# A projected bias formed by weighted sums on VectorE and one product with a column of ones

### What does this kernel compute?

```python
def _L2_cond_ref(x, subject_id, weight, bias):
    W = weight[subject_id]
    b = bias[subject_id]
    y = jnp.einsum('bnh,boh->bno', x, W) + b[:, None, :]
    return y

def _L3_cond_ref(hidden, profile_ids, down_w, down_b, up_w, up_b, ln_g, ln_b):
    Wd = down_w[profile_ids]              # 512 x 128
    bd = down_b[profile_ids][:, None]
    ...
    z = jax.nn.relu(jnp.einsum('bsh,bhk->bsk', hidden, Wd) + bd)
    y = hidden + jnp.einsum('bsk,bkh->bsh', z, Wu) + bu
    ...
x = x + _L0_cond_ref(...)                 # diffusion
x = x + _L1_cond_ref(...)                 # pooling
x = x + _L2_cond_ref(x, itok_B_0_7, L2_cond_weight, L2_cond_bias)
x = x + _L3_cond_ref(x, itok_B_0_6, ...)  # adapter
```

### What was edited?

A new tile down_b (128 x 128) holds the sum over the four blocks of wd, each weighted per partition with its column of the linear bias; VectorE makes it in four operations, each of which waits for the one before (`weigh_down`), right behind `add_identity`. TensorE then sums its partitions with one product with a column of ones, in place of the four products. (The diff also wraps the loading of tokens in a helper, with the same loads.)

```diff
--- before.py
+++ after.py
@@ -135,6 +135,7 @@
         b_col = sb("b_col", [P, KD])
         bd_col = sb("bd_col", [P, 1])
         bz = sb("bz", [P, 1])
+        down_b = sb("down_b", [P, P])
         g_row = sb("g_row", [P, 2, D])
         start_row = sb("start_row", [P, 2, D])
         rest_row = sb("rest_row", [P, 2, D])
@@ -259,6 +260,7 @@
         vh_ready = sem("vh_ready")
         vl_ready = sem("vl_ready")
         bz_ps = sem("bz_ps")
+        down_b_made = sem("down_b_made")
         bz_ready = sem("bz_ready")
         wt_ps = sem("wt_ps")
         wth_ready = sem("wth_ready")
@@ -778,9 +784,8 @@
                         ins = mm(pair_a[:, blk(hb)], wn[:, ob, blk(hb)], wd[:, ob, :],
                                  start=ob == 0, stop=ob == KD - 1)
                 ins.then_inc(v_ps, 1)
-                for ob in range(KD):
-                    ins = mm(BZ, wd[:, ob, :], b_col[:, ob:ob + 1], start=ob == 0, stop=ob == KD - 1)
-                ins.then_inc(bz_ps, 1)
+                pe.wait_ge(down_b_made, KD * n + KD)
+                mm(BZ, down_b[:, :], ones[:, 0:1], start=True, stop=True).then_inc(bz_ps, 1)
 
             def block_sums(n):
 
@@ -1438,6 +1443,16 @@
                 ident_all = ident[:, :].rearrange("p (o h) -> p o h", o=1).to_broadcast([P, KD, P])
                 dve.tensor_tensor(w_diagonal, w_diagonal, ident_all, ALU.add).then_inc(wn_ready, 1)
 
+            def weigh_down(n):
+
+                dve.wait_ge(wt_loaded, 64 * n + 64)
+                wait_past(dve, bz_ps, n)
+                dve.tensor_scalar(down_b[:, :], wd[:, 0, :], b_col[:, 0:1], None, ALU.mult).then_inc(down_b_made, 1)
+                for ob in range(1, KD):
+                    dve.wait_ge(down_b_made, KD * n + ob)
+                    dve.scalar_tensor_tensor(out=down_b[:, :], in0=wd[:, ob, :], scalar=b_col[:, ob:ob + 1],
+                                             in1=down_b[:, :], op0=ALU.mult, op1=ALU.add).then_inc(down_b_made, 1)
+
             def mask_scores(n, h):
 
                 if h == 0:
@@ -1622,6 +1637,7 @@
                 first_diffuse(0, 2)
                 first_diffuse(0, 3)
                 add_identity(0)
+                weigh_down(0)
                 mask_scores(0, 0)
                 mask_scores(0, 1)
 
@@ -1675,6 +1691,7 @@
                 moments(0, 0)
                 subtract_mean(0, 0, 0)
                 add_identity(1)
+                weigh_down(1)
                 keep_x3(0, 1)
                 mask_scores(1, 0)
                 mask_scores(1, 1)
@@ -1759,6 +1776,7 @@
                 subtract_mean(n, q, 0)
                 if m is not None:
                     add_identity(m)
+                    weigh_down(m)
                 rest_z(n, 1)
                 if m is not None:
                     mask_scores(m, 0)
```

More of the change, by code:

```diff
@@ L378, in load_tokens, with load_next_tokens @@
                 tokens[n] = (token(itok_B_0_7, n, NSUB), token(itok_B_0_6, n, NPROF), token(itok_B_0_2, n, 3))
+            def load_next_tokens(n):
+                if n < B:
+                    load_tokens(n)
             def load_rows(n):
@@ L466, in first @@
                 load_next(1, 3)
-                load_tokens(2)
+                load_next_tokens(2)
             def steady(b, n, m, q):
@@ L479, in steady @@
                     load_next(m, 3)
-                    if m + 1 < B:
-                        load_tokens(m + 1)
+                    load_next_tokens(m + 1)
             def last():
```

### What does the profiler show before the change?

One profiled execution on the slowest core, in us unless ns is written; L12 is line 12 of the kernel. 1 busy time (PEld: TensorE's weight loads), 2 busy tenths in 40 slices (PEclk: granted clock), 3 DMA queues, 4 the chain that ended last, 5 costly groups with the idle time before them and its releaser, 6 DMA issues.

```text
span 553.6 us, 8994 instructions
## 1 busy us (share of the span) xinstructions
PE 530.6 (96%) x2838; PEld 417.1 (75%) x2838; DVE 467.9 (85%) x1164; ACT 312.3 (56%) x545; POOL 311.0 (56%) x283
## 2 busy tenths in 40 slices
PE   8996789999999999999999999999999999999995
PEld 3565576988688876888778885888778886888783
DVE  6548795999799997999889996999979998787677
ACT  5644663477635774576654775367655676335520
POOL 5156713597266944598275962589355872246241
PEclk9997999999999999999999999999999999999999
DMA  7974665585997579973898659965998847422563
GB/s 249 312 191 76 180 219 171 109 175 103 282 308 163 114 190 318 261 140 102 260 317 189 143 142 313 269 141 106 236 331 194 171 98 212 58 58 57 115 90 120
DMA packets 63942, 100.83 MB, mean 182 GB/s; under 512 B 10894, under 2 KB 16526, under 8 KB 63895
## 3 DMA queue, kind: packets, MB, share of 16 engines
q0 software_dynamic: 16544, 29.90, 33.0%
q1 hardware_dynamic: 38096, 53.54, 30.2%
q10 hardware_dynamic: 9254, 16.81, 8.0%
HBM read 67.43 MB, written 31.98 MB: 180 GB/s over the span
## 4 chain that ended last, share of the span: by engine, by line
PE 84%; DVE 7%; ACT 4%; issue 3%; POOL 1%; DMA 1%; ACTq 0%; DVEq 0%
PE y L697 37%; PE front_ps L755 10%; PE front_ps L836 8%; PE front_ps L697 6%; PE front_ps L778 5%; PE front_ps L711 4%; PE front_ps L763 3%; PE front_ps L769 2%; PE front_ps L800 2%; DVE x2f L1555 2%; ACT zh L1140 2%; DVE pn L1509 1%; PE front_ps L810 1%; PE front_ps L782 1%; PE y L737 1%
## 5 line engine op out<-in xcount | busy, mean ns | idle before, releaser
L583 POOL TENSOR_TENSOR norm<-norm 128x1 f32<-128x1 f32 x64 | 51.3, 801 | 150.5 <-DVE norm L1582 149.7
L697 PE MATMUL y<-wth,x2h 128*128 128x512 f32 x256 | 104.0, 406 | 0.0
L697 PE MATMUL y<-wth,x2l 128*128 128x512 f32 x256 | 100.2, 392 | 0.0
L697 PE MATMUL y<-wtl,x2h 128*128 128x512 f32 x256 | 100.0, 391 | 0.0
L601 POOL TENSOR_TENSOR x2l<-x2f,x2h 128x1024 fp32r<-128x1024 f32 x32 | 76.8, 2400 | 14.6 <-ACT x2h L1017 14.4
L564 POOL TENSOR_TENSOR xd<-xn 128x1024 f32<-128x1024 f32 x28 | 54.7, 1954 | 44.2 <-DVE x L1428 22.7
L1555 DVE SCALAR_TENSOR_TENSOR x2f<-alb,small,front_ps 128x128 f32<-128x128 f32 x256 | 70.7, 344 | 1.7 <-POOL x2l L601 0.4
L836 PEld LDWEIGHTS front_ps<-th_pt,x 128*128 128x128 f32 x512 | 62.0, 190 | 6.9 <-DVE x2f L1555 4.1
L836 PE MATMUL front_ps<-th_pt,x 128*128 128x129 f32 x512 | 64.7, 278 | 2.5 <-DVE x2f L1555 1.0
L590 POOL DMA_DIRECT2D out<-o_sb x58 | 57.1, 1056 | 8.1 <-ACT o_sb L1157 7.1
L1017 ACT ACTIVATE x2h<-x2f 128x1024 fp32r<-128x1024 f32 x32 | 34.0, 1062 | 46.6 <-DVE x2f L1555 46.6
(11 more groups left out here) (138 smaller groups left out, 1092.3 us busy)
## 6 DMA issues: line engine op xcount, KB each, us to landing
xn<-in_x SPq DMA_DIRECT2D x32, 512.0 KB, 7.7
out<-x ACTq DMA_DIRECT2D x58, 256.0 KB, 4.0
out<-o_sb POOLq DMA_DIRECT2D x58, 256.0 KB, 6.4
xu<-in_x SPq DMA_DIRECT2D x21, 512.0 KB, 7.8
xu<-in_x POOLq DMA_DIRECT2D x21, 512.0 KB, 7.6
wn_wd<-in_L_cond_weight SPq DMA_DIRECT2D x8, 1024.0 KB, 6.6
wn_wd<-in_L_cond_down_w SPq DMA_DIRECT2D x8, 256.0 KB, 6.6
up_row<-in_L_cond_up_b SPq DMA_DIRECT2D x8, 256.0 KB, 4.3
```

Of the source, the lines that this page charges most:

```text
L583: pool.tensor_tensor(rstd[:, r:r + 1], ve[:, r:r + 1], minus_half[:, :], ALU.pow).then_inc(rstd_ready, 1)
L697: ins = mm(dst, lhs, rhs, start=first and q == 0, stop=last and q == len(parts) - 1, skip_group_check=True)
```

### What were the times without the change?

| | |
|---|---|
| time, median of 3 runs | 557.05 us (556.64 to 557.39) |
| profiled execution | 555.42 us |
| its span, granted clock of TensorE | 553.6 us, 0.992 |
| TensorE busy | 530.6 us (96%) |
| VectorE busy | 467.9 us (85%) |
| ScalarE busy | 312.3 us (56%) |
| GpSimd busy | 311.0 us (56%) |
| chain that ended last | PE 84%, DVE 7%, ACT 4%, issue 3% |

### Did it help?

The kernel now needs 1.4% more time.

The changed kernel takes 564.63 us (median of 6 executions, 561.67 to 567.43) against 557.45 us for the kernel before beside it: ratio 1.0136, 95% interval 1.0111 to 1.0162, so it is slower by 1.4%. Two later comparisons of the same two kernels gave 1.0092 (1.0045 to 1.0139) and 1.0089 (1.0053 to 1.0125). Ratios leave disturbed executions out, medians don't, so the two need not agree to the last digit. The profiled execution took 564.73 us, its span is 562.9 us (553.6 before), and TensorE's mean granted clock is 0.986 (0.992 before).

The account below looks back on a forecast made before the run. TensorE, busy 96% of the span, was taken to bound the kernel, tied to a chain on other engines around the change. 557.05 + 4.3 - 0.9 = 560.4 us, stated as 560.2, range 557.6 to 561.8.

Parts of the forecast that it names:

- the delay by the added operations: VectorE ahead of the masking: four dependent operations, 1.4 us per batch; 4.3 us together pass into TensorE's wait.
- TensorE's saved 0.6 us per batch: Bias products before the transposes of pn: six of eight passes removed; only batches 1 and 7 gain, 0.9 us together.
- the full saving of 4.7 us: Rival on TensorE: 0.6 us counts in all eight batches, VectorE's delay finds slack, 552.3 us; faster by over 0.2%: 0.12.
- the four operations take 1.4 us: VectorE's weighing on 128x128 blocks: each operation waits for the one before, 0.35 us each, 1.4 us per batch.
- the masking's slack in five batches: Masking's waits for TensorE in the middle batches, 0.22, 0.98, 0.40, 0 and 1.08 us, absorb part of the added work.
- each operation costs only its own length: VectorE ahead of the masking: each added operation priced at 0.35 us from VectorE's rows, with no hold by GpSimd counted.
- The single terms: VectorE's delay left after slack in the five middle batches: 1.18, 0.42, 1.0, 1.4 and 0.32 us.

Follow-up runs that it names:

- the three kernels made for comparison: The changed kernel with GpSimd's first sum behind zl (560.51 us), with VectorE's half alone (564.92 us), with TensorE's half alone (556.69 us).

### Why was the prediction wrong?

**The main cause.** The changed kernel is 1.4% slower (564.63 against 557.45 us; 0.9% in each of two later comparisons). About half of the later 0.9% is the delay by the added operations, which the prediction had counted. The other half it had not: VectorE's added 1.4 us per batch stands right before GpSimd's sum of two shifted copies of the input, and pushes operations of VectorE with two SBUF inputs behind the start of that sum. Such an operation is then held until GpSimd is done, which costs it 1.4 to 1.7 us. In those batches the way from the first product that spreads the scores over the partitions (the score spread) to the transposes of pn grows from between 14.2 and 14.6 us to over 17 us, and TensorE runs out of work for 2.4 to 4.4 us. With one wait added that starts GpSimd's sum only behind VectorE's operations, and all of the added work kept, the kernel took 560.51 us beside 562.50 for the changed kernel on one chip, and 560.14 beside 564.60 on another. By the ratios to the kernel before, which measured 557.11 us on the one chip and 558.18 on the other, the wait takes the loss from 0.92% to 0.49% and from 0.89% to 0.37%. What is left, 3.4 and 2.0 us by the medians, is the delay, together with whatever the added wait itself costs.

**That TensorE's saved 0.6 us per batch would fall into a wait: right.** With that half alone (the weighed block made for the first batch only) the kernel took 556.69 us against 557.11 (ratio 1.0007, 0.9968 to 1.0047), where the full saving of 4.7 us would give 552.4. TensorE's wait for pn went from 5.3 us in 3 batches to 9.6 us in 7.

**That the four operations take 1.4 us: right when they run alone.** They took 0.28 us and three times 0.35 us. The prediction let what exceeds the masking's slack in five batches, 4.3 us together, pass into TensorE's wait, and forecast 560.2 us. The kernel in which none of these operations is held took 560.5 and 560.1 us, 3.4 and 2.0 us above the kernel before, where the prediction had 3.2. In its two profiled executions the masking of these batches starts later than before by 3.8 and 4.3 us in all. The single terms did not come out (forecast 1.18, 0.42, 1.0, 1.4 and 0.32 us; measured 1.2, 1.3, 0.5, 0.8 and 0.1 in the one, 0.5, 1.3, 1.0, 0.7 and 0.8 in the other), as the slack of a batch changes from one execution to the next. That the sum fits as closely as this is in part luck.

**That each operation costs only its own length, and that this is all that passes into the chain: wrong.** This is the step that failed. The prediction treated GpSimd as standing apart, and priced the operations by VectorE's rows alone. It should have asked what GpSimd does in the same microseconds. GpSimd's sum starts 1.65 us behind the score spread. In the kernel before, two operations of VectorE with two SBUF inputs stand ahead of the masking: the adding of the identity, and zl, the subtraction that forms the low part of the adapter's activation. They were over by then, in batch 4 by 0.9 us (in batch 5 just so):

```profile
279.49 0.69 DVE L1439 TENSOR_TENSOR wn_wd<-wn_wd,ident 128x512 f32<-128x512 f32 x1 [1.65 <-DMA bd_col<-in_L_cond_down_b]
280.10 0.69 DVE L1562 TENSOR_TENSOR zl<-x2f,zh 128x512 fp32r<-128x512 f32 x1
...
281.68 1.89 POOL L564 TENSOR_TENSOR xd<-xn 128x1024 f32<-128x1024 f32 x1 [2.13 <-ACT xn L1017]
```

With 1.4 us more to do the margin was gone. Batch 5 of the changed kernel just came through:

```profile
353.58 2.13 PE L769 MATMUL front_ps<-th_pt,v_col 128*128 128x512 f32 x4
...
354.61 0.68 DVE L1577 TENSOR_TENSOR zl<-x2f,zh 128x512 fp32r<-128x512 f32 x1
355.21 0.68 DVE L1466 TENSOR_TENSOR pn<-front_ps,mask 128x512 f32<-128x512 f32 x1
355.23 1.89 POOL L570 TENSOR_TENSOR xd<-xn 128x1024 f32<-128x1024 f32 x1 [2.13 <-ACT xn L1022]
```

zl (L1577) was started before GpSimd's sum (POOL L570) and took its usual 0.68 us; the score spread is L769. A batch earlier a weighted sum met the start of GpSimd's sum and took 1.98 us. The distance of the transposes to those of the batch before was 64.18 us in the one and 66.68 us in the other. When the batch's weights and its bias bd_col land decides when VectorE can start, and that moves by a microsecond or more from batch to batch; over three profiled executions of the changed kernel 7 of 15 middle batches were hit.

The trace of the kernel before showed the hold already, later on the way from the score spread to the transposes, as an operation on 128x8 elements that lasts until two operations of GpSimd, a sum and a difference, are done (timeline, batch 5):

```profile
352.23 2.19 POOL L564 TENSOR_TENSOR xd<-xn 128x1024 f32<-128x1024 f32 x1
...
352.57 3.11 DVE L1494 TENSOR_TENSOR small<-small 128x8 f32<-128x8 f32 x1
...
354.08 1.56 POOL L595 TENSOR_TENSOR wul<-wu,wuh 128x512 fp32r<-128x512 f32 x1
```

Both inputs of L1494 are in SBUF. It ends at 355.68 us, GpSimd's second operation at 355.64. Its neighbour L1497, of the same size, takes 0.17 us. A mean of 2577 ns for eight columns in the list of groups was the hint that went unread. (This hold is in both kernels, with a mean of 2650 ns after the change, so it is no part of the loss.) The Trainium skill, in "SBUF — State Buffer", section "Who interferes with whom", says that a VectorE instruction with two SBUF inputs contends with a GpSimd instruction that reads SBUF, and that the order of issue decides who blocks. This case's traces agree: the eight operations held ahead of the masking all started 0.02 to 0.35 us behind GpSimd's sum and ended 0.14 to 0.55 us behind its end.

**TensorE's clock: not in the prediction, a part of the loss.** In the first profiled execution TensorE was without work for 4.37 us in batch 3, and its granted clock went to the lower level of 1.2 GHz for some 7 us. The first of these rows is that stretch of the changed kernel, the second the same stretch of batch 3 in the kernel before; behind the engines' busy times stands the mean granted clock, 0.63 and 1.00:

```profile
227.00:236.00 9.00, 8.25 (x42) 8.03 (x43) 7.53 (x19) 4.04 (x19) 4.55 (x4) 0.63 0.85 190
...
221.00:230.00 9.00, 9.00 (x62) 8.19 (x61) 8.58 (x26) 4.05 (x19) 5.88 (x6) 1.00 1.09 291
```

The product through W then took 6.41 us in place of 3.82, so 2.6 of that batch's 6.5 us are the clock's. The six timed executions had mean clocks of 0.979 to 0.988 where the profiled one before had 0.992, and the two slowest (567.2 and 567.4 us) had the two lowest. The two later profiles of the changed kernel show it too. In the second the clock was at 0.50 throughout from 228 to 233 us, behind the held batch 3 and 2.97 us without work. In the third it was there from 166 to 169 and from 364 to 367 us, behind the held batches 2 and 5 and 2.5 us without work each, and once, from 68 to 70 us, where nothing ahead of the masking was held. In the profiles of the kernel before and of the three kernels made for comparison the clock was at 1.00 from 54 us to the last few microseconds. So the clock fell in four of the eight held batches, and a part of what the holds cost is paid in it: in the later of the two comparisons the median granted clock was 0.990 with GpSimd's sum put behind and 0.986 in the changed kernel, about 2 us of 560 by estimate. The Trainium skill's "TensorE: Matmul & The Clock Gate", section "What's actually happening", names the same two levels, 1.2 and 2.4 GHz.

**What stays open.** The late landing of bd_col in batch 3 of the first profile (bd_col's longest time from issue to landing was 8.4 us, and 7.3 us in the kernel before) was not seen again: the longest landings in the two later profiles of the changed kernel were 7.2 and 7.7 us; whether the change makes such landings likelier was not tried. The kernel that puts GpSimd's sum behind also delays GpSimd, up to about a microsecond in some batches; what that costs by itself is not known, so the share of the holds, 2 to 4.5 us by the medians and 2.4 to 2.9 by the ratios, is no exact price. Why the first comparison lost 1.4% and the later two 0.9% was not tried either; the number of batches that are hit differs between executions.

### What carries over to other kernels?

Before work is added to VectorE, look in the timeline at what GpSimd does in the same microseconds: here an operation with two SBUF inputs that started behind a GpSimd sum on SBUF cost the rest of that sum, not its own length. An operation whose busy time is out of all proportion to its size can be the mark of a hold, even where the profile shows no wait. And where a margin of a few tenths of a microsecond decides, price the batch that misses it as well: here 1.4 us of work made a batch 3 us longer, and 6.5 us where the loads were late and TensorE's clock fell.

### What was not expected of the hardware?

The hold is not shown as idle time but as the held operation's own length: 0.35 us became 1.86 to 2.02 us, 0.68 us became 2.38 us, 0.69 us became 2.09 us. It struck three kinds of operation, identity (tensor and tensor), weighted sum (scalar, tensor and tensor) and zl, but not the masking, which has one input in PSUM and took its usual 0.68 us beside the same GpSimd sum. GpSimd is held in turn when VectorE's operation started first. Its sum took its usual 1.89 us beside most held operations, 1.99 us when it began while the last weighted sum had 0.2 us to go, and 2.32 us when zl had 0.6 us to go, as in batch 4 of a later execution of the changed kernel:

```profile
290.71 0.68 DVE L1577 TENSOR_TENSOR zl<-x2f,zh 128x512 fp32r<-128x512 f32 x1
...
290.83 2.32 POOL L570 TENSOR_TENSOR xd<-xn 128x1024 f32<-128x1024 f32 x1 [2.13 <-ACT xn L1022]
```

Here zl started 0.12 us ahead of the sum, and GpSimd lost 0.4 us. In batch 2 of the same execution zl started 0.15 us behind the sum and was held for 1.7 us.
